# One kernel of eight cores: keys loaded a head at a time, first tiles transposed by TensorE, weight pieces summed by VectorE

**Profiler page.** How to read it: one execution, slowest core, us unless ns; L and a number is a source line. 1 busy time by engine, 2 the same in 40 slices (tenths; PEclk the granted TensorE clock), 3 DMA queues, 4 the chain that set the end, 5 groups by cost and what they waited for, 6 DMA issues and landing times.

```text
span 3791.9 us, 55452 instructions; the slowest of 8 cores (3762.6 to 3791.9 us)
## 1 busy us (share of the span) xinstructions
PE 3353.6 (88%) x16900; PEld 1578.0 (42%) x16900; DVE 1994.9 (53%) x3087; ACT 1735.8 (46%) x2668; POOL 520.8 (14%) x293
## 2 busy tenths in 40 slices
PE   1899737787784899999999999999999999999999
PEld 0344324444451344444444444444444444444444
DVE  6678435444435766666667777777765121111211
ACT  3156345566762476777666666666652000000000
POOL 1000000000000133333333233333320000000000
PEclk8999868898897999999999999999999999999999
DMA  9569987697778666676656666666647544344441
GB/s 210 135 195 272 208 226 169 181 235 205 198 214 190 212 198 212 198 207 199 207 184 208 204 201 211 204 202 212 200 154 242 144 120 133 109 135 129 104 138 59
DMA packets 485348, 698.44 MB, mean 184 GB/s; under 512 B 265664, under 2 KB 376256, under 8 KB 463424
## 3 DMA queue, kind: packets, MB, share of 16 engines
q1 hardware_dynamic: 449328, 658.72, 58.9%
q0 software_dynamic: 35728, 36.18, 6.6%
HBM read 575.77 MB, written 94.37 MB: 177 GB/s over the span
## 4 chain that ended last, share of the span: by engine, by line
PE 45%; DVE 16%; DMA 16%; ACT 12%; issue 7%; SPq 3%; ACTq 0%; DVEq 0%; POOL 0%; POOLq 0%
PE bank L880 12%; PE quad L880 12%; DMA h<-arena 8%; DVE arena L1150 5%; PE quad L811 5%; PE bank L706 4%; PE quad L706 4%; ACT arena L1284 3%; DMA arena<-wu 3%; PE bank L775 2%; ACT arena L1289 2%; DVE hmx L1143 2%; DMA arena<-woT 2%; DVE arena L1021 2%; PE bank L754 2%
## 5 line engine op out<-in xcount | busy, mean ns | idle before, releaser
L811 PE MATMUL quad<-arena 128*128 128x512 fp8e4 x5120 | 1151.2, 379 | 73.0 <-ACT arena L1380 58.1
L811 PEld LDWEIGHTS quad<-arena 128*128 128x128 bf16 (+1 forms) x5120 | 492.6, 98 | 703.5 <-issue 126.3
L657 POOL TENSOR_TENSOR arena<-arena 128x1024 fp8e4<-128x1024 fp8e4 x240 | 483.5, 2035 | 1054.7 <-DVE arena L1021 582.0
L811 PE MATMUL bank<-arena 128*128 128x512 fp8e4 x2048 | 483.9, 379 | 1.4 <-DVE arena L1200 1.4
L1284 ACT ACTIVATE arena<-arena,wsc 128x1024 int16<-128x1024 f32 x384 | 419.6, 1138 | 82.7 <-DMA arena<-wg 33.8
L880 PE MATMUL bank<-arena 128*128 128x512 fp8e4 x2048 | 444.6, 379 | 0.0
L880 PE MATMUL quad<-arena 128*128 128x512 fp8e4 x2048 | 444.6, 379 | 0.0
L1254 DVE TENSOR_TENSOR arena<-arena 128x512 bf16<-128x512 bf16 x64 | 27.0, 422 | 691.2 <-ACT arena L1438 683.3
L1380 ACT ACTIVATE arena<-quad 128x512 f32<-128x512 f32 x384 | 225.0, 586 | 249.8 <-DVE bank L1225 179.5
L1384 ACT ACTIVATE arena<-quad,c_ag 128x512 bf16<-128x512 f32 x256 | 175.8, 687 | 279.2 <-PE quad L811 174.4
L811 PEld LDWEIGHTS bank<-arena 128*128 128x128 f16 x2048 | 199.9, 98 | 243.8 <-issue 2.3
(11 more groups left out here) (139 smaller groups left out, 3169.3 us busy)
## 6 DMA issues: line engine op xcount, KB each, us to landing
arena<-wd SPq DMA_DIRECT2D x256, 512.0 KB, 5.4
arena<-wg SPq DMA_DIRECT2D x64, 1024.0 KB, 6.6
arena<-wu SPq DMA_DIRECT2D x64, 1024.0 KB, 6.9
arena<-wg SPq DMA_DIRECT2D x128, 512.0 KB, 5.5
arena<-wu SPq DMA_DIRECT2D x128, 512.0 KB, 5.6
h<-arena SPq DMA_DIRECT2D x256, 128.0 KB, 5.6
arena<-h SPq DMA_DIRECT2D x16, 2048.0 KB, 8.4
arena<-woT POOLq DMA_DIRECT2D x20, 1024.0 KB, 26.8
```

The lines of the kernel that those rows point to most:

```text
L657: e.tensor_tensor(wb(nb, out, 2 * j, 1024), wb(nb, a, 2 * j, 1024), wb(nb, b, 2 * j, 1024), ALU.subtract, saturate=False).then_inc(s[sem]. ...
L811: mm = e.matmul(bank(dst), xa(p, a, f), wb(nb, b, f), start=(start and f == 0), stop=(f == 7), skip_group_check=not start)
```

**Timings so far.**

| what | value |
|---|---|
| time, median of 3 runs | 3806.0 us |
| time of the profiled execution | 3793.4 us |
| its span (slowest core) | 3791.9 us |
| PE busy | 3353.6 us, 88% of the span |
| DVE busy | 1994.9 us, 53% |
| ACT busy | 1735.8 us, 46% |
| POOL busy | 520.8 us, 14% |
| PE busy 0 to 100 us | 16.4 us |
| PE busy 440 to 500 us | 11.8 us |
| granted TensorE clock, mean | 0.952 |

**Reference program.**

```python
# x: [8, 2048, 2048] f32
xn = layernorm(x)                       # no weight, eps 1e-5
# attention: 16 query heads, 4 key/value heads, head size 128, causal
xqkv = quant_input(xn) @ wqkv.T         # rows scaled to +-127 by their largest value, rounded
q, k, v = split(xqkv, 2048, 512, 512); q, k = apply_rope(q, k)
probs = softmax(q @ k.T / sqrt(128) + causal)
o = rmsnorm(probs @ v) * norm_w
s = quant_input(o) @ wo.T
# feed-forward, weights rounded to -1, 0, 1 by their mean absolute value
h = silu(bit_linear(xn, w_gate)) * bit_linear(xn, w_up)   # 2048 -> 8192
h = rmsnorm(h) * ln_weight
g = silu(bit_linear(h, w_down))                           # 8192 -> 2048
out = x + s * g
```

**Patch.**

- The keys come back from HBM one head at a time, in four DMAs where there was one for all four heads. Of the three parts of the rows the first is issued ahead of attention, the second among the scores of heads 2 to 11, the third among those of heads 18 to 27. The third load of queries moves behind the first of the second part.
- Row tiles 0 to 5 are transposed by TensorE into two PSUM banks and copied to their place by ScalarE, two copies each. Those two banks are kept from the units before unit 36.
- The sine and cosine tables are made ahead of tile 3 and no longer ahead of tile 1. The schedule starts tiles 4 and 5 one unit later.
- The first two pieces of the gate weights are loaded at unit 29, and the output projection's first weights after the first eight heads.
- In attention VectorE sums all 98 pieces, ScalarE none.

The diff, with a line of context:

```diff
@@ -54,14 +54,23 @@
+def unit_bank(i):
+    return i % 6 if i < 36 else i % 8
+PRIOR = {i: max([j for j in range(i) if unit_bank(j) == unit_bank(i)], default=None) for i in range(len(UNITS))}
...
-    seq = [("A", 0), ("V", 0), ("B", 0), ("C", 0), ("X", 0), ("mm", 0), ("A", 1), ("V", 1), ("tab",),
+    seq = [("A", 0), ("V", 0), ("B", 0), ("C", 0), ("X", 0), ("mm", 0), ("A", 1), ("V", 1),
            ("B", 1), ("C", 1), ("X", 1), ("mm", 1), ("A", 2), ("V", 2), ("B", 2), ("C", 2), ("X", 2), ("mm", 2),
-           ("A", 3), ("V", 3), ("B", 3), ("C", 3), ("X", 3)]
-    start = {3: 4, 5: 5} | {27 + 6 * k: 6 + k for k in range(8)} | {73: 14, 77: 15}
+           ("tab",), ("A", 3), ("V", 3), ("B", 3), ("C", 3), ("X", 3)]
+    start = {4: 4, 6: 5} | {27 + 6 * k: 6 + k for k in range(8)} | {73: 14, 77: 15}
     k = 0
@@ -125,8 +134,7 @@
-    odd = sum(i % 2 for i in range(NPQ, k + 1))
-    return ("pcv", odd) if k >= NPQ and k % 2 else ("pc", k + 1 - odd)
+    return ("pcv", k + 1 - NPQ) if k >= NPQ else ("pc", k + 1)
@@ -393,6 +401,13 @@
+    def transposed(e, s, t):
+        if t < 6:
+            e.wait_ge(s["xev"].h, 2 * t + 2)
+        else:
+            e.wait_ge(s[f"xT{t % 2}"].h, (t // 2 - 2) * 16)
@@ -407,14 +422,15 @@
-        def load_k(i):
-            last = max(n for n, (t, m) in enumerate(UNITS) if t < (4, 8, NT)[i])
-            for j in range(8):
-                e.wait_ge(s[f"rq_st{j}"].h, stored(last, j) * 16)
+        def load_k(i, g):
+            if g == 0:
+                last = max(n for n, (t, m) in enumerate(UNITS) if t < (4, 8, NT)[i])
+                for j in range(8):
+                    e.wait_ge(s[f"rq_st{j}"].h, stored(last, j) * 16)
             t0, t1 = ((0, 4), (4, 8), (8, NT))[i]
-            dst = at("kTall", KT, NKV * S, BF16).rearrange("p (h n) -> p h n", n=S)[:, :, t0 * 128:t1 * 128]
-            e.dma_start_transpose(dst, qk_d[t0 * 128:t1 * 128, 2048:2560]).then_inc(s[f"kT_in{i}"].h, 16)
+            e.dma_start_transpose(at("kTg", KT + g * 4096, S, BF16)[:, t0 * 128:t1 * 128],
+                                  qk_d[t0 * 128:t1 * 128, 2048 + g * 128:2176 + g * 128]).then_inc(s[f"kT_in{i}"].h, 16)
@@ -441,23 +457,20 @@
         e.dma_start(neg, neg_d).then_inc(s["c_neg"].h, 16)
-        load_piece(0)
-        load_piece(1)
         for item in QKV:
...
                 load_x(item[1] + 2)
-            elif item[0] == "X":
+            elif item[0] == "X" and item[1] >= 6:
                 t = item[1]
                 e.wait_ge(s["xb"].h, t + 1)
-                if t >= 6:
-                    e.wait_ge(s["mm"].h, max(i for i, u in enumerate(UNITS) if u[0] == t - 6) + 1)
-                    e.wait_ge(s["xf_st"].h, (t - 5) * 16)
+                e.wait_ge(s["mm"].h, max(i for i, u in enumerate(UNITS) if u[0] == t - 6) + 1)
+                e.wait_ge(s["xf_st"].h, (t - 5) * 16)
                 e.dma_start_transpose(at("xft", XF + (t % 6) * 4096, 2048, BF16).rearrange("p (f n) -> p f n", n=128),
...
                 t = item[1]
-                e.wait_ge(s[f"xT{t % 2}"].h, (t // 2 + 1) * 16)
+                transposed(e, s, t)
                 e.dma_start(xf_d[t], at("xft", XF + (t % 6) * 4096, 2048, BF16)).then_inc(s["xf_st"].h, 16)
@@ -466,22 +479,32 @@
                     s[f"rq_st{n % 8}"].h, 16)
+                if i == 29:
+                    load_piece(0)
+                    load_piece(1)
                 if i == 87:
...
                     e.wait_ge(s["xi"].h, NT)
-                    load_k(0)
-                    for k in range(3):
-                        load_q(k)
+                    for g in range(NKV):
+                        load_k(0, g)
+                    load_q(0)
+                    load_q(1)
             elif item[0] == "piece":
...
-        load_k(1)
-        load_k(2)
         wo_n = 0
         for item in ATT:
+            if item[0] == "sc" and item[1] in (2, 5, 8, 11):
+                load_k(1, item[1] // 3)
+                if item[1] == 2:
+                    load_q(2)
+            elif item[0] == "sc" and item[1] in (18, 21, 24, 27):
+                load_k(2, (item[1] - 18) // 3)
             if item[0] == "pv" and item[2] == 1 and item[1] % 4 == 3 and item[1] // 4 + 3 < 16:
@@ -636,7 +659,10 @@
         for k, (qb, o) in enumerate(OLOADS):
-            if k >= 2:
+            if k < 2:
+                e.wait_ge(s["pvm"].h, 16)
+            else:
                 e.wait_ge(s["wom"].h, max(16 * z + 4 * OORDER[z].index(n) for z, n in OLOAD if OLOAD[z, n] == k - 2) + 4)
@@ -695,15 +721,30 @@
         for item in QKV:
-            if item[0] == "mm":
+            if item[0] == "X" and item[1] < 6:
+                t = item[1]
+                if t == 0:
+                    e.wait_ge(s["c_ident"].h, 16)
+                e.wait_ge(s["xb"].h, t + 1)
+                for hf in range(2):
+                    if t > 0:
+                        e.wait_ge(s["xev"].h, 2 * t - 1 + hf)
+                    for f in range(8):
+                        mm = e.transpose(banks[6 + hf].ap().bitcast(BF16)[:, f * 128:(f + 1) * 128],
+                                         xb(t)[:, (hf * 8 + f) * 128:(hf * 8 + f + 1) * 128], ident)
+                    mm.then_inc(s["xtm"].h, 1)
+            elif item[0] == "mm":
                 i = item[1]
...
                 e.wait_ge(s[f"wq_in{m}"].h, 32)
-                e.wait_ge(s[f"xT{t % 2}"].h, (t // 2 + 1) * 16)
-                if i >= 8:
-                    evicted(i - 8)
+                transposed(e, s, t)
+                if PRIOR[i] is not None:
+                    evicted(PRIOR[i])
+                elif i >= 36:
+                    e.wait_ge(s["xev"].h, 12)
                 for f in range(NF):
-                    mm = e.matmul(bank(i % 8), xf(t, f), wq(m, f), start=(f == 0), stop=(f == NF - 1))
+                    mm = e.matmul(bank(unit_bank(i)), xf(t, f), wq(m, f), start=(f == 0), stop=(f == NF - 1))
                 mm.then_inc(s["mm"].h, 1)
@@ -716,7 +757,7 @@
-                    e.wait_ge(s[f"kT_in{qb}"].h, 16)
+                    e.wait_ge(s[f"kT_in{qb}"].h, 64)
                 e.wait_ge(s[f"qh_in{k % 3}"].h, (k // 3 + 1) * 16)
@@ -951,7 +992,8 @@
                 tables()
-                scale_tables(0)
+                for t in range(3):
+                    scale_tables(t)
             elif what == "B":
@@ -971,7 +1013,7 @@
                 c.done(v.tensor_single_scalar(ax, t1, INV127, ALU.mult))
-                if t > 0:
+                if t > 2:
                     scale_tables(t)
@@ -988,10 +1030,10 @@
                 c.wait()
-                c.done(v.tensor_tensor(t1, bank(i % 8).rearrange("p (h k n) -> p h k n", k=2, n=64),
+                c.done(v.tensor_tensor(t1, bank(unit_bank(i)).rearrange("p (h k n) -> p h k n", k=2, n=64),
                                        bass.AP(ct.tensor, ct.offset, [ct.ap[0], [0, 4], [0, 2], [1, 64]]), ALU.mult))
                 c.done(v.tensor_tensor(t2.rearrange("p (h k n) -> p h k n", k=2, n=64),
-                                       bank(i % 8).rearrange("p (h k n) -> p h k n", k=2, n=64),
+                                       bank(unit_bank(i)).rearrange("p (h k n) -> p h k n", k=2, n=64),
                                        bass.AP(stb.tensor, stb.offset, [stb.ap[0], [0, 4], [0, 2], [1, 64]]),
@@ -1059,9 +1101,9 @@
                        s["pve"])
-            elif what == "piece" and item[1] % 2:
+            elif what == "piece":
                 k = item[1]
-                v.wait_ge(s["pc_in1"].h, (k // 2 + 1) * 16)
+                v.wait_ge(s[f"pc_in{k % 2}"].h, (k // 2 + 1) * 16)
                 c.done(v.reduce_sum(wacc[:, k:k + 1], wp(k), axis=AX.X, apply_absolute_value=True), s["pcv"])
@@ -1311,18 +1353,26 @@
                 a.wait_ge(s["spb"].h, t + 1)
-                if t >= 2:
-                    a.wait_ge(s[f"xT{t % 2}"].h, (t // 2) * 16)
+                if 2 <= t < 8:
+                    a.wait_ge(s["xtm"].h, 2 * t - 2)
+                elif t >= 8:
+                    transposed(a, s, t - 2)
                 c.wait()
...
                                     scale=st("c_sp", t)), s["xi"])
+            elif what == "X" and item[1] < 6:
+                t = item[1]
+                for hf in range(2):
+                    a.wait_ge(s["xtm"].h, 2 * t + hf + 1)
+                    c.done(a.activation(at("xfh", XF + t * 4096 + hf * 2048, 1024, BF16),
+                                        banks[6 + hf].ap().bitcast(BF16), ACT.Copy), s["xev"])
             elif what == "rope":
...
                     a.wait_ge(s["vset"].h, 1)
-                    c.done(a.activation(vdst(t), bank(i % 8).rearrange("p (g n) -> p g n", n=128), ACT.Copy,
+                    c.done(a.activation(vdst(t), bank(unit_bank(i)).rearrange("p (g n) -> p g n", n=128), ACT.Copy,
                                         scale=st("c_ax", t)), s["evv"])
@@ -1348,8 +1398,6 @@
                                    s["ex"] if half else None)
```

(2 more changed lines are left out.)

**Effect.** The edit saved 0.57% of the run time.

The changed kernel takes 3783.0 us (median of 9 runs) against 3806.0 us before (median of 9). Against the kernel before it runs at a ratio of 0.9943, with a 95% interval of 0.9929 to 0.9956: 22 us faster, and by less than 2%. Runs in which one die ran at a lower clock are left out of every ratio.

What follows compares the result with a forecast made beforehand. The prediction took a different queue to bound each of three stretches: start, head of attention, rest of attention. From the profiled 3793.4 us, 28 - 4 + 22 = 46 us less gave 3747 us, between 3705 and 3790 us.

Steps and rivals of the forecast that it cites:

- The start, forecast at 28 us less 4: Start: TensorE transposes begin dense matmuls near 80 us, 28 us less; tiles 4 and 5 and late loads return about 4.
- The head of attention, forecast at 22 us: Start of attention: keys issued in small parts let pieces through early, gaining 22 us of SyncE's 30.46 us hold.
- The forecast's path: Start of attention: first piece lands 18.52 us after SyncE's hold; VectorE waits for it, and PE for VectorE.
- The sums on VectorE, forecast at 0, give or take 20 us: Rest of attention: VectorE's 49 more sums, 112 us, fit its idle time; buffers and DMA set the pieces' pace.
- The feared way to the slower side: Attention: paired sums and waits lengthen each of 32 late heads by 2.5 us, 80 us, giving about 3827 us.
- 28 - 4 + 22: Whole kernel: start gain, start give-back and head-of-attention gain, together 46 us less than the profiled 3793.4 us.
- The range: Whole kernel: time between 3705 and 3790 us, with 3747 us expected.
- the term for the key loads: Start of attention: 22 us gained by issuing keys in small parts, since the transposes still have to be moved.

Runs made afterwards that it cites:

- small pieces: Changed kernel with pieces 32 to 47 loading only 64 of 2048 columns, sums still over the whole buffer; projection end to first query block's end took 87.0 us.

**Why the prediction was right for the start and wrong for the head of attention.**

The main cause of the 22 us is the start. With only the transposes by TensorE, the order of the tables and the later first pieces in, and attention as before, the kernel ran at 0.9959 of the time before (0.9937 to 0.9981), 16 us. These three were not taken apart by a run; the trace shows the first of them, 3.56 us of TensorE and ScalarE where a DMA took 29.23 us behind a hold of SyncE of 17.39 us. The other parts together add some 6 us, which the intervals do not set apart from nothing. They change attention's waits thoroughly and its length hardly.

**The start, forecast at 28 us less 4.** The forecast read the start as PE waiting for a 29.23 us DMA transpose and put the first long row of matmuls at 80 us. It began at 84 us (108 before), and with a stop ahead of tile 4 the projection ended 23.5 us earlier (median of the cores), against 24 forecast. That the two agree so closely is partly luck, because a part of the 23.5 us was the clock: cores 0 to 3 had a granted clock of 0.94 to 0.95 between 240 and 400 us before and 1.00 after, and gained 27 us; cores 4 to 7, at 1.00 in both profiles there, gained 19. Why the clock differed is not shown. The mechanism held; its size is 19 us on cores of equal clock, and 16 in the time.

**The head of attention, forecast at 22 us. This is the step that failed.** The forecast took SyncE's 30.46 us in the issue of the key loads for the thing to remove, and wrote that the key loads in small parts "let the pieces through early" (the pieces are the 1 MB loads of the gate and up weights that are summed beside attention). That hold is gone, but TensorE's standstill is not. Before, it was 27 to 42 us long on the eight cores; in the changed kernel it is 16 to 18 us and stands at about 480 to 500 us. The stretch from the end of the projection to the end of the first query block went only from 118.0 to 109.1 us, with all parts of the change. The small key DMAs are worth 3.5 us of it, which single profiles do not resolve, and nothing measurable in the time: with the keys loaded as before the kernel ran at 0.9936 of the time before (0.9911 to 0.9962), against 0.9943.

What the term left out is the traffic of the output projection's first weights. The hold at the key loads was mostly theirs: the same two key loads held SyncE for 39.68 us beside these weights, 16.94 us with seven eighths of them left out, and 14.91 us with them loaded later. The change moved them behind the eighth head, where SyncE was then held 13.32 us at a query load, and the piece behind it took 20.51 us to land. With the weights loaded early and the keys in small parts the standstill stood early again, at about 450 to 467 us, 18 to 22 us long. Only with seven eighths of the weights left out did it go (7 to 9 us, in the changed kernel), and the stretch fell by 19 us. The forecast did set the transposes against its 30.46 us but not the output weights, although that wait stood beside GpSimd's queue at 62.5% of the DMA engines.

The forecast's path was off as well. It had the first piece late for VectorE, and PE waiting for VectorE; on the profiled core TensorE waited 41.83 us for ScalarE, whose own sum of a piece had waited 40.32 us. VectorE was held in the same way, so this did not change the sum.

The DMA engines' share was 0.98 in this stretch on the profiled core before and 0.93 after, with about 25.5 and 25.9 MB moved, and rearranging loads gave at most 12 us of the 118 (106.2 us, with the sums back on ScalarE). Taking bytes out gave more: 22 us for 15 MB of pieces, 19 us for 3.7 MB of output weights. But DMA traffic is not all that fills the stretch. With the small pieces the share fell to 0.69 and the stretch still took 87.0 us, not the 55 to 70 expected if the DMA engines' work alone set its length: most heads then took 3.80 us of VectorE, and the output weights still made a standstill of 13 to 15 us.

**The sums on VectorE, forecast at 0, give or take 20 us.** This held within what the runs resolve. With the even sums put back on ScalarE the kernel ran at 0.9932 (0.9899 to 0.9966), not set apart from the changed kernel. PE's waits in attention added up to 217 us with them back and to 212 us without. The feared way to the slower side, 2.5 us more for each late head, did not occur: query blocks 2 to 4 took 597.2 us with all sums on VectorE and 594.6 us with half of them, where 80 us were feared. The sums have a price of 0.7 to 1.0 us a head where pieces arrive faster than VectorE sums them, as they did with pieces cut to 32 KB.

**The time.** The sum forecast 46 us of gain from 28 - 4 + 22, and 22 us were measured. The range held the time, because it was wide, but the gain was forecast at twice its size. The larger part of what is missing is the term for the key loads: 22 us were forecast, and the stretch gave 9 with all parts of the change. The start gave 16 us of its 24 in the time.

**What to carry to other kernels.**

When an engine is held at a wait, look at what the DMA engines do in that same time before you count the wait as gain. Here their share was near 1.0, and clearing the wait moved a good part of the idle time and did not remove it. Ask which loads must pass in the stretch, and take them out of it, or move them to a stretch whose share is low; here 140 to 200 us had a DMA share of 0.11 to 0.12 before and 0.22 to 0.27 in the changed kernel, though no run tried that. Weigh loads by the time they take and not by their bytes: 3.7 MB of one kind were worth nearly as much as 15 MB of the other. A transpose that TensorE can do while it waits anyway is the opposite case: here it took work off the full queue and put it on an idle engine.

**What was not expected of the hardware.**

- The same two transposing key loads held SyncE for 39.68 us with GpSimd's converting loads beside them, 16.94 us with seven eighths of those left out, and 14.91 us with them later. This hold at an issue thus measured for the greater part the traffic of another queue.
- A load of only 32 KB took 12.71 us to land while GpSimd's queue was loading weights, in the changed kernel with small pieces, and VectorE waited 13.47 us for it, though the median landing of such a load in that kernel was 1.9 us.
- Sixteen 128x128 transposes by TensorE took 1.86 us at a granted clock of 0.50 and 1.05 us at 1.00. With ScalarE's two copies of about 1 us the tile was ready 3.56 us after the first began, at the lower clock. The 240 ns of one 128-column matmul elsewhere in the trace had suggested 3.8 us for the transposes alone; in a row they overlap.
